# Spreading the maxima of the last fourteen score units, three of them beside tile 0's relative values

**Trace summary.** One profiled execution on the slowest core, in us unless ns is written; L12 is line 12 of the kernel. 1 busy time (PEld: TensorE's weight loads), 2 busy tenths in 40 slices (PEclk: granted clock), 3 DMA queues, 4 the chain that ended last, 5 costly groups with the idle time before them and its releaser, 6 DMA issues.

```text
span 219.9 us, 4818 instructions
## 1 busy us (share of the span) xinstructions
PE 191.6 (87%) x1882; PEld 142.5 (65%) x1882; DVE 155.7 (71%) x351; ACT 124.2 (56%) x198; POOL 102.5 (47%) x156
## 2 busy tenths in 40 slices
PE   7995598999788896799675989999999999999990
PEld 4652367776577774567553657578867878787890
DVE  6798698999999999417969585789564355662024
ACT  4810028728777885645754796596536854654210
POOL 9207451449656879833996816350881030030003
PEclk9997559999999999999999999999999999999997
DMA  5376999563000000004140004110000000010001
GB/s 162 109 199 172 240 285 289 99 185 115 19 3 1 12 3 9 11 14 168 44 173 3 1 15 182 24 72 3 0 0 0 1 3 0 0 48 3 0 0 48
DMA packets 14438, 14.93 MB, mean 68 GB/s; under 512 B 1872, under 2 KB 11344, under 8 KB 14416
## 3 DMA queue, kind: packets, MB, share of 16 engines
q1 hardware_dynamic: 12928, 12.92, 19.7%
q10 hardware_dynamic: 1488, 1.71, 3.2%
HBM read 12.33 MB, written 2.29 MB: 66 GB/s over the span
## 4 chain that ended last, share of the span: by engine, by line
PE 53%; DVE 24%; ACT 7%; DMA 6%; issue 4%; SPq 3%; POOL 1%; ACTq 1%; POOLq 0%; DVEq 0%
PE ps L786 17%; DVE mq L1377 7%; PE ps L689 5%; PE ps L771 5%; PE ps L647 4%; DVE R L1408 4%; PE ps L627 4%; PE ps L606 4%; PE ps L574 2%; DMA k_st<-k_way 2%; DVE ps L1405 2%; DMA k_way<-k_part 2%; ACT R L976 2%; ACT poth L992 2%; PE ps L810 2%
## 5 line engine op out<-in xcount | busy, mean ns | idle before, releaser
L1377 DVE TENSOR_REDUCE mq<-ps 128x2 f32<-128x512 f32 x64 | 40.9, 680 | 3.6 <-PE ps L606 3.6
L786 PE MATMUL ps<-hid,h_upper 128*128 128x512 f32 x128 | 41.0, 401 | 1.1 <-issue 0.5
L606 PE MATMUL ps<-k_st,q_st 128*128 128x256 bf16 x128 | 24.1, 305 | 6.1 <-DMA k_st<-k_way 4.5
L786 PEld LDWEIGHTS ps<-hid,h_upper 128*128 128x128 f32 x128 | 23.4, 188 | 7.3 <-DVE hid L1538 1.0
L627 PE MATMUL ps<-flat,k_st 128*128 128x128 bf16 x256 | 19.6, 219 | 6.8 <-ACT poth L992 6.2
L786 PE MATMUL ps<-hid,h_lower 128*128 128x512 f32 x64 | 25.0, 391 | 0.0
L1234 POOL TENSOR_SCALAR rstd<-mv 128x2 f32<-128x2 f32 x12 | 3.1, 261 | 46.0 <-DVE mv L1481 45.6
L1219 POOL COPY flat<-q_st 128x512 bf16<-128x512 bf16 x32 | 22.0, 690 | 3.2 <-PE ps L539 3.2
L627 PEld LDWEIGHTS ps<-flat,k_st 128*128 128x128 bf16 x256 | 15.1, 97 | 11.7 <-issue 10.2
L992 ACT ACTIVATE poth<-ps 128x512 f32<-128x512 f32 x32 | 18.9, 591 | 6.1 <-DVE ps L1405 6.0
L1408 DVE TENSOR_TENSOR R<-ps,R 128x512 f32<-128x512 f32 x32 | 21.8, 681 | 0.0
(11 more groups left out here) (152 smaller groups left out, 419.0 us busy)
## 6 DMA issues: line engine op xcount, KB each, us to landing
h_whole<-in_h SPq DMA_DIRECT2D x2, 1024.0 KB, 5.3
k_st<-k_way SPq DMA_DIRECT2D x12, 128.0 KB, 4.6
q_way<-q_part SPq DMA_DIRECT2D x4, 192.0 KB, 3.8
k_way<-k_part SPq DMA_DIRECT2D x4, 192.0 KB, 2.8
k_st<-k_way ACTq DMA_DIRECT2D x6, 128.0 KB, 4.4
q_st<-q_way SPq DMA_DIRECT2D x6, 128.0 KB, 4.5
slide<-in_relv SPq DMA_DIRECT2D x1, 768.0 KB, 7.4
xT_sb<-in_xT SPq DMA_DIRECT2D x2, 256.0 KB, 3.1
```

The source lines that it names most:

```text
L606: last = mm(ps[:, n % 2, e * S:(e + 1) * S], positions(f, b, h), keys(b, h), start=True, stop=True)
L786: last = mm(ps[:, BANKS[f][o], :], h_part[layer][m][:, c:c + P], hid[f][:, layer, a, k, :], start=(k == 0 and n == 0), stop=(k == NO - 1 a ...
L1377: v.tensor_reduce(mq[:, at, h:h + 2], ps[:, n % 2, :].rearrange("p (h j) -> p h j", h=2), AX.X, ALU.max).then_inc(nat_read, 1)
```

**Starting point.**

| what | value |
|---|---|
| median of 3 runs | 221.12 us (220.9 to 221.28) |
| profiled execution | 221.7 us, span 219.9 us |
| TensorE busy | 191.6 us (87%) |
| VectorE busy | 155.7 us (71%) |
| ScalarE busy | 124.2 us (56%) |
| GpSimd busy | 102.5 us (47%) |
| chain that ended last | PE 53%, DVE 24%, ACT 7%, DMA 6% |

**Reference program.**

```python
rel_idx = jnp.clip(pos[None, :] - pos[:, None], -MAX_REL, MAX_REL) + MAX_REL
rel_k = rel_k_emb[rel_idx]
rel_v = rel_v_emb[rel_idx]
scores = jnp.einsum('bihd,bjhd->bhij', Q, K) * inv_sqrt_dk
scores = scores + jnp.einsum('bihd,ijd->bhij', Q, rel_k) * inv_sqrt_dk
attn = jax.nn.softmax(scores, axis=-1)
ctx = jnp.einsum('bhij,bjhd->bihd', attn, V)
ctx = ctx + jnp.einsum('bhij,ijd->bihd', attn, rel_v)
```

**Modification.** The maxima of units 18 to 31 no longer follow units 0 to 13 one by one: eleven (18 to 28) are spread over units 0 to 15, and units 29, 30 and 31 stand at units 16, 17 and 18, beside tile 0's relative values, whose second half is split in two for it. The groups of relative scores are moved to other units as well. The relative values of tile 0, which were made in banks 0 and 1, take two banks each from the pairs that the score units use in turn. Two of the turned values go to bank 7, not 2; the last shift's turning, copying and cutting go to unit 19, and its placing behind the loads of the residual and the mask; one flattening on GpSimd is moved by a unit.

```diff
--- before.py
+++ after.py
@@ -104,7 +104,11 @@
     [("xv", 1)],
     [("rel", 10)]]
 
-REL_BEHIND = {0: 11, 1: 12, 3: 13, 4: 14, 5: 15, 7: 16, 8: 17, 9: 18, 11: 19}
+REL_BEHIND = {1: 11, 2: 12, 4: 13, 5: 14, 7: 15, 8: 16, 10: 17, 11: 18, 14: 19}
+
+MAX_BEHIND = {0: 18, 1: 19, 3: 20, 4: 21, 6: 22, 7: 23, 9: 24, 10: 25, 12: 26, 13: 27, 15: 28, 16: 29, 17: 30, 18: 31}
+
+PE_RV = (16, 17)
 
 
 PAIRS = [step for steps in STEPS_BEHIND for step in steps if step[0] in ("rel", "fold") or step[1] == 0]
@@ -112,20 +116,18 @@
     PAIRS.append(("unit", at))
     if at in REL_BEHIND:
         PAIRS.append(("rel", REL_BEHIND[at]))
+    if at in PE_RV:
+        PAIRS.append(("rv", PE_RV.index(at)))
 PAIRS += [("rv", 3), ("rv", 2)]
 
-PE_RV = (16, 17)
-
-
-
-TURN_BANK = (7, 7, 2, 2, 2, 2, 2, 7)
+
+
+TURN_BANK = (7, 7, 7, 7, 2, 2, 2, 7)
 
 EARLY_SHIFTS = (AHEAD - 1) // G
 
 
 def bank_of(what, n):
-    if what == "rv" and n < 2:
-        return 0
     return 3 + 2 * (PAIRS.index((what, n)) % 2)
 
 
@@ -450,13 +452,12 @@
             sp.dma_start(slide[:], relv).then_inc(ld_slide, 16)
             sp.dma_start(w3_sb[:], w3.rearrange("(k p) o -> p k o", p=P)).then_inc(ld_w3, 16)
             place_shift(0, 1)
-            for half in range(2):
-                place_shift(1, half)
-
+            place_shift(1, 0)
             sp.wait_ge(relv_ready, 2)
             for f in range(2):
                 sp.dma_start(xb[:, 0, 4 * f:4 * f + 4, :], x[f]).then_inc(ld_x_nat, 16)
             sp.dma_start(mask_in[0], mask[0]).then_inc(ld_mask[0], 16)
+            place_shift(1, 1)
             for layer, w in ((0, h1), (1, h2)):
                 sp.wait_ge(near_ready, B * G + 2 * G * (layer + 1))
                 sp.dma_start(h_whole[layer][:].rearrange("p (k o) -> p k o", k=NO),
@@ -554,6 +555,8 @@
                     pe.wait_ge(kT_copied, 2)
                 elif kind == "xv":
                     pe.wait_ge(xv_copied, 1)
+                elif kind == "rv":
+                    pe.wait_ge(relv_copied, m + 1)
                 else:
                     pe.wait_ge(near_added, m + 1)
                     pe.wait_ge(exp_other, m + 1)
@@ -667,12 +670,8 @@
                         pe.wait_ge(slide_centred, 2)
                 if 0 not in steps:
                     pass
-                elif f == 1:
+                else:
                     pair_free("rv", 2 * f + half)
-                elif half == 0:
-                    pe.wait_ge(nat_read, 2 * UNITS)
-                else:
-                    pe.wait_ge(relv_copied, 1)
                 bank = bank_of("rv", 2 * f + half)
                 for e in steps:
                     kk = 4 * half + e
@@ -835,20 +834,25 @@
                     attention_out(0)
                 if q == 28:
                     cross_q(0)
-                if q + AHEAD == UNITS:
+                if q == 19:
                     turn_shift(2 * B - 1)
-                if q in (6, 10):
+                if q in (6, 10, 14, 18):
                     turn_values(q // G - 1)
-                if q + AHEAD < UNITS:
-                    natural(q + AHEAD)
+                if q in MAX_BEHIND and q not in PE_RV:
+                    natural(MAX_BEHIND[q])
                 if q >= LAG:
                     values(q - LAG)
                 if q in REL_BEHIND:
                     relative(REL_BEHIND[q])
-                if q in (14, 18, 22, 26):
+                if q in (22, 26):
                     turn_values(q // G - 1)
-                if q in PE_RV:
-                    relative_values(0, PE_RV.index(q))
+                if q == 16:
+                    relative_values(0, 0)
+                    natural(MAX_BEHIND[q])
+                if q == 17:
+                    relative_values(0, 1, (0, 1))
+                    natural(MAX_BEHIND[q])
+                    relative_values(0, 1, (2, 3))
                 if q == 24:
                     turn_heads(0)
                 if q == 27:
@@ -1082,8 +1086,10 @@
                 if u % G == 0 and u >= G:
                     copy_shift(u // G - 1)
             for q in range(UNITS):
-                if (q + AHEAD) % G == 0 and q + AHEAD <= UNITS:
-                    copy_shift((q + AHEAD) // G - 1)
+                if q in MAX_BEHIND and MAX_BEHIND[q] % G == 0:
+                    copy_shift(MAX_BEHIND[q] // G - 1)
+                if q == 19:
+                    copy_shift(2 * B - 1)
                 if q > G and q % G == LAG - 1:
                     copy_values(q // G - 1)
                 if q == 23:
@@ -1272,16 +1278,21 @@
                 flatten(q)
             cut_shift(EARLY_SHIFTS - 1)
             for q in range(UNITS):
-                if (q + AHEAD) % G == 0 and q + AHEAD <= UNITS:
-                    cut_shift((q + AHEAD) // G - 1)
+                if q in (3, 9):
+                    cut_shift(MAX_BEHIND[q] // G - 1)
                 keep_border(q)
-                if q + 3 < UNITS:
+
+                if q == 22:
+                    flatten(q + 2)
+                if q != 21 and q + 3 < UNITS:
                     flatten(q + 3)
+                if q in (15, 19):
+                    cut_shift(6 + (q == 19))
                 if q in (11, 12):
                     lower_gate_weights(q - 11)
                 if q == 8:
                     centre_slide()
-                if q == 19:
+                if q == 20:
                     first_residual(0)
                 if q == 24:
                     reciprocal_deviation(0, 0, 0)
@@ -1544,12 +1555,12 @@
                     add_biases()
             for q in range(UNITS):
                 add_relative(q)
-                if q in (6, 10):
+                if q in (6, 10, 14, 18):
                     keep_values(q // G - 1)
-                if q in (15, 19, 23, 27):
+                if q in (23, 27):
                     keep_values(q // G - 1)
-                if q + AHEAD < UNITS:
-                    maxima(q + AHEAD)
+                if q in MAX_BEHIND:
+                    maxima(MAX_BEHIND[q])
                 if 18 <= q < 20:
                     turn_relative(0, q - 18)
                 if q == 20:
```

**After the run.** The edit cost 4.6% of the run time.

The changed kernel takes 231.53 us (median, 230.28 to 231.61); the kernel before, on the same chip, 221.2 us. The ratio is 1.0456 (95% interval 1.0419 to 1.0493): 10.3 us slower, where 1.4 us faster had been forecast. The profiled execution of the changed kernel spans 229.8 us, 9.9 us more than the 219.9 us before.

A forecast was written before the change was run, and what follows sets the result against it. VectorE was taken to set the pace from 52 to 88 us, with an idle stretch behind. Gain 4.3 us, given back 0.9 and 2.0 us: -1.4 us, passed on to the end, 219.8 us, range 217.6 to 222.0 us.

The forecast's parts named there:

- units 0 to 15 gain 4.3 us: Ahead of tile 0's relative values: three units' maxima fewer, counted 3.7 us, plus 0.6 us from the later cut; 4.3 us gained.
- the cut comes behind unit 19, 0.6 us more: On GpSimd: the last cut no longer stands ahead of unit 15's border copy, so relative values start earlier, 0.6 us gained.
- given back at unit 18, 2.0 us: At unit 18, where VectorE is already busy: the last maxima, 1.55 us, and small steps finishing the shift cost about 2.0 us.
- Two units' matmuls inside the relative values, 0.9 us: Inside tile 0's relative values: two units' score matmuls now stand there, 2 x 0.44 us, 0.9 us given back in all.
- The way to lose that was named: At unit 24: the last shift lands too late for its flattening, scores stall by 3 us, time 222.6 us.
- the pairs of banks for the relative values: In tile 0's relative values: taking them into the pairs costs nothing, since each pair's last reader is over by then.

**Why the prediction was wrong.**

**Main cause.** A unit is counted here at the start of its large addition on VectorE. Of the 9.83 us by which the profiled run was late at unit 25, 8.45 us lie between units 18 and 25, the stretch in which tile 0's heads are put together; the forecast had 2.0 us for it, for VectorE's last maxima and the small steps behind them. The larger part comes from GpSimd's queue, which is worked in order. The change lets the last shift be cut there (four GpSimd steps), and puts unit 24's flattening (the copy of its queries, for which TensorE's scores wait) and the residual a unit later. The stretch took 24.89 us in the changed kernel, and 24.87 us with the last relative group two units earlier and the last placing fed from older data. Leaving out the cut as well made it 21.52 us, putting the flattening back 19.23 us, the maxima 17.42 us (with the cut back at unit 14), the residual 16.76 us; before the change it was 16.44 us. So 6.3 us are GpSimd's (with what they cost TensorE in clock) and 1.8 us VectorE's. In times: with the last relative group two units earlier, putting the maxima and with them the cut back took the kernel from 230.1 to 225.9 us, the flattening and the residual from there to 222.9 us.

**Step "units 0 to 15 gain 4.3 us" failed.** By unit 14 VectorE had the maxima of ten units to do instead of fourteen, and the changed kernel was there 3.15 us earlier (84.84 against 87.99 us). But 1.06 us of that stood already at unit 0, ahead of all that moved, so 2.1 us were gained. The step took the stretch for VectorE's and took 1 us off for the other engines. In the chain of waits of the kernel before, VectorE stands from 50 to 57 us and from 80 to 88 us; between, although it is busy 9.9 of 10 us, the chain goes over TensorE and ScalarE, as here:

```profile
72.46 0.57 PE ps L647 x16
73.03 0.56 PE ps L574 x8
73.59 0.45 PE ps L627 x8
74.03 0.44 PE ps L606 x4
```

The step also left out a wait: the placing of the shift for units 16 to 23 must come after the last relative group, which the diff moves from unit 11 to unit 14. GpSimd then idled 5.61 us in front of unit 16's flattening, and unit 16 came 0.30 us later than before instead of earlier. Moving that group alone to unit 12 gave 1.5 us; with the maxima back behind units 0 to 13, where the wait was longer, 6.9 us. And it put the other moved steps at nothing: with the maxima, that group, the flattening and the residual back, unit 14 still came 1.1 us later than before, counted from unit 0 (37.25 against 36.11 us). With the wait cured and the last cut left out, at the full clock, the relative values began 1.6 us and unit 18 came 0.4 us earlier than before, counted from unit 0, where 4.3 us and 4.3 less 0.9 us had been counted: the gain is real, and well under half of the forecast.

**Step "the cut comes behind unit 19, 0.6 us more" failed.** It priced the cut where it leaves and not where it arrives. At unit 19 it held GpSimd for 3.6 us in front of two flattenings, and the two additions beside it and the residual took 3.77 us instead of 1.53 us. Without those four steps, in a kernel with the last relative group early and the last placing fed from older data, the time was 226.5 us instead of 229.6 us.

**Step "given back at unit 18, 2.0 us" held** for VectorE's own part. From unit 18 to 19 the additions are 4.11 us apart, 1.94 us before: 2.17 us. "Two units' matmuls inside the relative values, 0.9 us" held nearly: at the full clock, from the start of the relative values to unit 18's addition, it was 8.49 us with them (last relative group early, last cut left out) and 7.32 us before, 1.2 us more; the price of 0.44 us a unit left out the second, shorter group of matmuls that each unit's maxima need (0.13 us each in that chain).

**The way to lose that was named, a wait for the last placing, 222.6 us** (221.1 less 1.4 plus its 3 us of stall makes 222.7 us). It looked right on the page: TensorE waited 3.3 us for unit 24's flattening, just behind the placing. It was not the cause. With the placing fed from data that was long there, the kernel took 230.8 us instead of 231.5 us, and with the last relative group early in both, fed from older data or not, units 14 to 31 came at the same times within 0.02 us. The wait was for GpSimd's queue: the change had also put unit 24's flattening behind the border copy of unit 22, which the prediction did not price; that one step put back, with the maxima back and the last relative group early, was worth 2.2 us.

**Not foreseen: TensorE's clock.** TensorE was idle from 113.66 to 117.00 us. In that time the granted clock fell from 1.00 to 0.50 (1.2 GHz) and stayed there until 124 us, 0.75 and 0.74 on average from 110 to 120 and from 120 to 130 us, and the chain is TensorE's there. The changed kernel's chain of waits behind unit 24's flattening:

```profile
117.00 1.03 PE ps L630 x8
118.04 1.01 PE ps L650 x16
119.05 1.06 PE ps L697 x4
...
121.36 1.01 PE ps L630 x8
122.37 1.83 PE ps L706 x8
```

The same steps in the chain of the kernel with the maxima back behind units 0 to 13, where the clock was up at that point:

```profile
120.71 0.62 PE ps L630 x8
121.33 0.57 PE ps L650 x16
121.91 0.60 PE ps L697 x4
...
123.77 0.61 PE ps L630 x8
124.37 0.96 PE ps L706 x8
```

5.94 us against 3.36 us: 2.6 us of the 4.1 us lost from unit 22 to 25 are clock. The Trainium skill ("TensorE: Matmul & The Clock Gate", Part 1) gives the engine two levels, 1.2 and 2.4 GHz, the lower one when it has been idle; the trace agrees, with 1.83 us against 0.96 us for the same eight matmuls behind an idle time of 3.34 us. The forecast treated a stall as costing its own length. The long wait is not the only thing ahead of a fall, though: with the last relative group early and the placing fed from older data the clock stood at 0.50 from 112 us, before TensorE's 2.69 us of waiting for unit 24 began.

**What stays open.** 1.8 us of the time remain with the maxima, the last relative group, the flattening and the residual back (222.9 against 221.1 us). Counted from unit 0, 1.4 us of it are there at unit 18 (50.01 against 48.58 us) and 0.3 us more come by unit 25. So most of it stands ahead of unit 18, with moves that no run undid: the places of the other relative groups, the pairs of banks for the relative values, which the forecast put at nothing, the banks of the turned values and the order of the transfers. Which of them costs it was not tried. Behind unit 18, in that run's trace, the last shift's write, behind the loads of the residual and the mask, took 4.8 us from its issue to the placing (2.1 us before), and unit 24's flattening waited 1.09 us for the placing; whether this is the 0.3 us was not tried either. Several of the kernels also show a clock of 0.75 to 0.97 from 90 to 100 us, others 1.00, which blurs steps of about a microsecond.

**What to carry to other kernels.**

Before work is moved to an idle stretch, follow it through every engine that it touches: here VectorE was idle beside the relative values, but the moved maxima drag a cut on GpSimd and a transfer behind them, into a stretch where GpSimd was already busy 7.24 of 10 us and holds, in order, what TensorE waits for. Search the waits of everything that moves, not only of what is meant to: a transfer that must not overwrite what a moved matmul still reads was the first loss. And when the profile says that an engine waited for a transfer just before it went on, take the transfer away before believing it.

**What the runs showed of the hardware.**

Work on GpSimd and additions on VectorE with two inputs in the on-chip memory can hold each other. One such addition (128 x 512, `catt`) took 0.75 us (median). In the changed kernel one took 1.50 us beside the last step of GpSimd's cut and a flattening, and the next 2.24 us beside that flattening and the residual, while the cut's step and the residual took 0.77 and 1.26 us, their usual time. It is not always VectorE that is held: in the kernel before, two additions beside a border copy and a flattening took 1.53 us together, no more than alone, and the flattening took 1.20 us instead of 0.66 us. So the cost of a GpSimd step beside such an addition depends on which step it is or when it starts; what decides it was not tried. The Trainium skill ("GPSIMD Engine Reference", Key points) says that GpSimd shares its SBUF interfaces with VectorE and contends with instructions that have two SBUF inputs; the traces agree, by a factor of two to three for VectorE beside the cut's step and the residual. The transpose of `relt`, which has one such input, took 1.24 us with GpSimd idle beside it and 1.22 us with a flattening beside it.
